# LSTM step on one core: in half 0, gates i and g closed and multiplied first, and forget moved into the scan as its multiplier

**Trace summary.** How to read it: one execution, slowest core, us unless ns; L and a number is a source line. 1 busy time by engine, 2 the same in 40 slices (tenths; PEclk the granted TensorE clock), 3 DMA queues, 4 the chain that set the end, 5 groups by cost and what they waited for, 6 DMA issues and landing times.

```text
span 478.8 us, 31908 instructions
## 1 busy us (share of the span) xinstructions
PE 464.7 (97%) x13133; PEld 422.4 (88%) x13146; DVE 382.0 (80%) x2794; ACT 272.0 (57%) x2122; POOL 7.8 (2%) x19
## 2 busy tenths in 40 slices
PE   8999999999999999999999999999999999999986
PEld 5989989989899898989989898898989989898885
DVE  7688788887787887788787787887788787787886
ACT  3656565565655656565565655656565565655553
POOL 6000000000000000000000000000000000000000
PEclk9999999999999999999999999999999999999999
DMA  7000000000000001010000001001000000000000
GB/s 232 15 5 3 5 27 3 15 17 4 26 5 26 4 5 27 3 27 4 14 16 4 26 5 27 3 5 27 3 27 4 15 16 4 15 5 16 3 5 25
DMA packets 5666, 8.62 MB, mean 18 GB/s; under 512 B 624, under 2 KB 5008, under 8 KB 5520
## 3 DMA queue, kind: packets, MB, share of 16 engines
q1 hardware_dynamic: 5312, 6.42, 4.6%
q10 hardware_dynamic: 208, 0.15, 0.1%
HBM read 4.48 MB, written 2.10 MB: 14 GB/s over the span
## 4 chain that ended last, share of the span: by engine, by line
PE 86%; ACT 5%; DVE 4%; issue 2%; DMA 1%; ACTq 0%; POOL 0%; POOLq 0%; DVEq 0%
PE ig_ps L886 33%; PE fo_ps L886 19%; PE ig_ps L787 7%; PE f_ps L886 7%; PE ig_ps L891 5%; PE fo_ps L787 4%; PE side_ps L805 3%; DVE H_hi L525 2%; PE f_ps L787 2%; ACT scan_in L352 2%; ACT so L356 2%; PE f_ps L891 1%; PE fo_ps L891 1%; DMA bias_rows<-in_L_cond_b_dram 1%; ACT tc L360 1%
## 5 line engine op out<-in xcount | busy, mean ns | idle before, releaser
L886 PE MATMUL ig_ps<-H_hi,wh_hi 128*128 128x32 f16 x2550 | 244.8, 180 | 0.0
L886 PE MATMUL ig_ps<-H_hi,wh_lo 128*128 128x32 f16 x2550 | 242.8, 180 | 0.0
L886 PEld LDWEIGHTS ig_ps<-H_hi,wh_hi 128*128 128x128 f16 x2550 | 166.3, 96 | 0.0
L886 PE MATMUL fo_ps<-H_hi,wh_hi 128*128 128x32 f16 x1020 | 158.6, 187 | 7.9 <-DVE H_hi L525 2.7
L886 PEld LDWEIGHTS ig_ps<-H_hi,wh_lo 128*128 128x128 f16 x2550 | 155.9, 96 | 0.0
L886 PE MATMUL fo_ps<-H_hi,wh_lo 128*128 128x32 f16 x1020 | 151.2, 180 | 0.0
L886 PE MATMUL ig_ps<-H_lo,wh_hi 128*128 128x32 f16 x1275 | 147.6, 176 | 0.0
L348 ACT ACTIVATE forget<-fo_ps 128x8 f32<-128x8 f32 x255 | 45.3, 178 | 174.2 <-PE fo_ps L891 174.2
L891 PE MATMUL ig_ps<-H_lo,wh_hi 128*128 128x8 f16 x1275 | 140.8, 167 | 0.0
L886 PEld LDWEIGHTS fo_ps<-H_hi,wh_hi 128*128 128x128 f16 x1020 | 84.4, 95 | 45.9 <-DVE H_hi L525 38.9
L352 ACT ACTIVATE scan_in<-ig_ps 128x16 f32<-128x16 f32 x510 | 99.9, 196 | 17.9
(11 more groups left out here) (154 smaller groups left out, 1191.8 us busy)
## 6 DMA issues: line engine op xcount, KB each, us to landing
out_dram<-o_sb SPq DMA_DIRECT2D x16, 128.0 KB, 2.3
x_in<-in_x_dram SPq DMA_DIRECT2D x15, 128.0 KB, 2.7
wh_sb<-in_L_cond_Wh_dram SPq DMA_DIRECT2D x2, 512.0 KB, 4.6
wx_sb<-in_L_cond_Wx_dram SPq DMA_DIRECT2D x2, 512.0 KB, 6.8
w_sb<-in_L_cond_weight_dram SPq DMA_DIRECT2D x1, 256.0 KB, 7.3
x_in<-in_x_dram ACTq DMA_DIRECT2D x1, 128.0 KB, 6.0
bias_rows<-in_L_cond_b_dram ACTq DMA_DIRECT2D x3, 4.0 KB
cond_sb<-in_cond_dram ACTq DMA_DIRECT2D x1, 8.0 KB
```

Source lines behind the costliest of these rows:

```text
L886: return nc.tensor.matmul(to[:, window, :], w[:, k, cols], part[k][:, s % WIN], start=False, stop=True, skip_group_check=True)
```

**Old kernel.**

| what | value |
|---|---|
| time, median of 3 runs (lowest to highest) | 480.57 us (480.47 to 482.36) |
| profiled execution: its own time / its span | 480.71 us / 478.8 us |
| PE busy | 464.7 us (97%), 13133 instructions |
| PE weight loads busy | 422.4 us (88%) |
| DVE busy | 382.0 us (80%), 2794 instructions |
| ACT busy | 272.0 us (57%), 2122 instructions |
| chain that ended last | PE 86%, ACT 5%, DVE 4%, issue 2%, DMA 1% |
| granted TensorE clock | full in every slice |

**Task.**

```python
xW = jnp.einsum('ntd,dk->ntk', x, Wx) + b
def step(carry, xw_t):
    prev_h, prev_c = carry
    a = xw_t + prev_h @ Wh
    i = jax.nn.sigmoid(a[:, :H])
    f = jax.nn.sigmoid(a[:, H:2 * H])
    o = jax.nn.sigmoid(a[:, 2 * H:3 * H])
    g = jnp.tanh(a[:, 3 * H:])
    next_c = f * prev_c + i * g
    next_h = o * jnp.tanh(next_c)
    return ((next_h, next_c), next_h)
...
x = x + lstm(x, h0=cond)
ys = y * scale                                   # y = cond
d = rsqrt(einsum('bi,io->bo', ys * ys, weight * weight) + EPS)
x = x + einsum('bsi,io->bso', x * ys[:, None, :], weight) * d[:, None, :]
```

**Modification.** In half 0, i and g are no longer written into the three-slot scan: ACT writes them into `gates0` as the first of its operations of a step, and DVE multiplies them out in one operation (`new0`), which puts the new term into the cells of the step before, between the old values. Forget of half 0 goes as every second element into `keep0`, whose other elements are zero, and the scan of half 0 (two elements per sequence) takes it as its multiplier; the product of forget and the old cell (`kept0`) is gone for half 0 and remains for half 1 (`kept1`). On PE, i and g of half 0 come ahead of forget in each group, so that i and g of half 0 are closed by the 20th and 21st product of a step (they were the 24th and 25th) and forget of the two halves by the 23rd and 25th (they were the 20th and 21st). The waits ahead of gate o are the same as before. `FILL` has other places and numbers.

```diff
-        forget = [sb(f"forget{q}", [P, KC, N]) for q in range(2)]
+        keep0 = [sb(f"keep0{q}", [P, 2 * N]) for q in range(2)]
+        forget1 = [sb(f"forget1{q}", [P, N]) for q in range(2)]
+        gates0 = [sb(f"gates0{q}", [P, 2, N]) for q in range(2)]
...
+        def cell_slot(t, h):
+            return cell_at(t, h)[:, 1:2 * N:2] if h == 0 else slot(cell_at(t, h), 2)
...
# ACT, step
+                act.wait_ge(ig_summed[0], t)
+                nc.scalar.activation(gates0[r][:], ig_ps[q][0][:, 0:2, s, :], ACT.Tanh,
+                                     scale=unscale_reg).then_inc(ig0_ready, 1)
                 for h in HALVES:
                     act.wait_ge(f_summed[h], t)
-                    nc.scalar.activation(forget[r][:, h], gate_f(q, h)[:, s, :], ACT.Sigmoid,
-                                         scale=unscale_reg).then_inc(forget_ready[h], 1)
-                for h in HALVES:
-                    act.wait_ge(ig_summed[h], t)
-                    nc.scalar.activation(gates_of(scan_in[r], h), ig_ps[q][h][:, 0:2, s, :], ACT.Tanh,
-                                         scale=unscale_reg).then_inc(cell1_terms if h == 1 else ig0_ready, 1)
+                    nc.scalar.activation(keep0[r][:, 1:2 * N:2] if h == 0 else forget1[r][:], gate_f(q, h)[:, s, :],
+                                         ACT.Sigmoid, scale=unscale_reg).then_inc(forget_ready[h], 1)
+                act.wait_ge(ig_summed[1], t)
+                nc.scalar.activation(gates_of(scan_in[r], 1), ig_ps[q][1][:, 0:2, s, :], ACT.Tanh,
+                                     scale=unscale_reg).then_inc(cell1_terms, 1)
...
# DVE
-            def kept(t):
-                r = t % 2
-                old = [cell_at(t - 1, h) for h in HALVES]
-                dve.wait_ge(forget_ready[0], t)
-                nc.vector.tensor_tensor(slot(scan_in[r][:, 0, 1], 2), forget[r][:, 0], slot(old[0], 2),
-                                        ALU.mult).then_inc(kept0_ready, 1)
...
+            def new0(t, to, made):
+                dve.wait_ge(ig0_ready, t + 1)
+                nc.vector.scalar_tensor_tensor(out=to, in0=gates0[t % 2][:, 1], scalar=1.0, in1=gates0[t % 2][:, 0],
+                                               op0=ALU.add, op1=ALU.mult).then_inc(made, 1)
+
+            def kept1(t):
                 dve.wait_ge(forget_ready[1], t)
-                nc.vector.tensor_tensor(slot(scan_in[r][:, 1, 1], 2), forget[r][:, 1], slot(old[1], 2),
+                nc.vector.tensor_tensor(slot(scan_in[t % 2][:, 1, 1], 2), forget1[t % 2][:], cell_slot(t - 1, 1),
                                         ALU.mult).then_inc(cell1_terms, 1)
...
+            def cell0(t):
+                old = cell_at(t - 1, 0)
+                dve.wait_ge(new0_ready, t)
+                nc.vector.tensor_tensor_scan(cell_at(t, 0)[:, 0:2 * N], keep0[t % 2][:], old[:, 1:2 * N + 1], 0.0,
+                                             ALU.mult, ALU.add).then_inc(c_ready[0], 1)
...
# DVE, step
-                    kept(t)
-                for h in HALVES:
-                    cell(t, h)
...
+                    new0(t, cell_at(t - 1, 0)[:, 2:2 * N + 1:2], new0_ready)
+                    kept1(t)
+                    cell0(t)
...
+                cell1(t)
...
# PE, recurrence
+                pe.wait_ge(o1_read, t)
                 pe.wait_ge(hi_made[0], t)
-                for h in HALVES:
-                    hi(F, h, 0)
-                    low_weight(F, h, 0)
-                pe.wait_ge(o1_read, t)
                 for gate in (G, I):
                     hi(gate, 0, 0)
                 for gate in (G, I):
                     low_weight(gate, 0, 0)
+                for h in HALVES:
+                    hi(F, h, 0)
+                    low_weight(F, h, 0)
                 pe.wait_ge(cell1_terms, 2 * t - 1)
                 hi(G, 1, 0)
...
                 pe.wait_ge(hi_made[1], t)
+                for gate in (G, I):
+                    hi(gate, 0, 1)
+                for gate in (G, I):
+                    low_weight(gate, 0, 1)
                 for h in HALVES:
                     hi(F, h, 1)
                     low_weight(F, h, 1)
-                for gate in (G, I):
-                    hi(gate, 0, 1)
                 pe.wait_ge(lo_made[0], t)
+                lo(G, 0, 0)
+                lo(I, 0, 0)
+                pe.wait_ge(lo_made[1], t)
+                last_product(G, 0)
+                last_product(I, 0).then_inc(ig_summed[0], 1)
+
                 for h in HALVES:
                     lo(F, h, 0)
-                for gate in (G, I):
-                    low_weight(gate, 0, 1)
-                pe.wait_ge(lo_made[1], t)
-                for h in HALVES:
                     last_product(F, h).then_inc(f_summed[h], 1)
-
-                for gate in (G, I):
-                    lo(gate, 0, 0)
-                last_product(G, 0)
-                last_product(I, 0).then_inc(ig_summed[0], 1)
-
                 hi(I, 1, 0)
```

More of the change, by code:

```diff
@@ L23 @@
 WARM_UPS = (7, 1, 3)
-FILL = {0: 5, 10: 3, 19: 7, 29: 13, 39: 8, 49: 8, 59: 9, 69: 8, 79: 13, 89: 6, 99: 5, 109: 13, 119: 8, 129: 7, 139: 9, 149: 8, 159: 13, 169: 6, 179: 5, 189: 13, 199: 8, 209: 7, 219: 9, 229: 8, 239: 13, 249: 10}
+FILL = {0: 3, 10: 13, 20: 6, 31: 13, 42: 5, 53: 7, 64: 10, 75: 6, 86: 8, 97: 7, 108: 9, 119: 8, 130: 5, 141: 11, 152: 7, 163: 4, 174: 13, 185: 6, 196: 5, 207: 13, 218: 4, 229: 7, 240: 11, 251: 9}
 def lstm_modulated_residual(
@@ L223, in lstm_modulated_residual @@
         forget_ready = [sem(f"forget_ready{h}") for h in HALVES]
-        kept0_ready = sem("kept0_ready")
+        new0_ready = sem("new0_ready")
         ig0_ready = sem("ig0_ready")
@@ L359, in step @@
                     act.wait_ge(c_ready[h], t + 1)
-                    nc.scalar.activation(tc[r][h], slot(cell_at(t, h), 2), ACT.Tanh,
+                    nc.scalar.activation(tc[r][h], cell_slot(t, h), ACT.Tanh,
                                          scale=0.5).then_inc(tc_ready[h], 1)
@@ L365, in first_gates @@
                 act.wait_ge(first_ig_summed[h], 1)
-                nc.scalar.activation(gates_of(scan_in[0], h), ig_ps[0][h][:, 0:2, 0, :],
+                nc.scalar.activation(gates0[0][:] if h == 0 else gates_of(scan_in[0], h), ig_ps[0][h][:, 0:2, 0, :],
                                      ACT.Tanh).then_inc(cell1_terms if h == 1 else ig0_ready, 1)
@@ L376, in first_tanh @@
                 act.wait_ge(c_ready[h], 1)
-                nc.scalar.activation(tc[0][h], slot(cell_at(0, h), 2), ACT.Tanh, scale=0.5).then_inc(tc_ready[h], 1)
+                nc.scalar.activation(tc[0][h], cell_slot(0, h), ACT.Tanh, scale=0.5).then_inc(tc_ready[h], 1)
             def first_o(h):
@@ L407, in _ @@
             nc.scalar.reg_load(unscale_reg, unscale[0:1, 0:1].bitcast(I32))
-            act.wait_ge(scan_set, 2 * 3)
+            act.wait_ge(scan_set, 2 * 4)
             act.wait_ge(state_set, 2)
@@ L451, in _ @@
                 nc.vector.memset(slot(scan_in[q][:, :, 1], 0), 1.0).then_inc(scan_set, 1)
+            for q in range(2):
+                nc.vector.memset(keep0[q][:], 0.0).then_inc(scan_set, 1)
             dve.wait_ge(condT_ready, 1)
@@ L493, in _, with cell1 @@
             dve.wait_ge(state_set, 5)
-            def kept(t):
-                r = t % 2
-                old = [cell_at(t - 1, h) for h in HALVES]
-                dve.wait_ge(forget_ready[0], t)
-                nc.vector.tensor_tensor(slot(scan_in[r][:, 0, 1], 2), forget[r][:, 0], slot(old[0], 2),
-                                        ALU.mult).then_inc(kept0_ready, 1)
+            def new0(t, to, made):
[3 more added lines that the diff above has]
+            def kept1(t):
                 dve.wait_ge(forget_ready[1], t)
-                nc.vector.tensor_tensor(slot(scan_in[r][:, 1, 1], 2), forget[r][:, 1], slot(old[1], 2),
+                nc.vector.tensor_tensor(slot(scan_in[t % 2][:, 1, 1], 2), forget1[t % 2][:], cell_slot(t - 1, 1),
                                         ALU.mult).then_inc(cell1_terms, 1)
[L506 to L517, removed]
+            def cell0(t):
[3 more added lines that the diff above has]
+                                             ALU.mult, ALU.add).then_inc(c_ready[0], 1)
+            def cell1(t):
+                dve.wait_ge(cell1_terms, 2 * t + 1)
+                nc.vector.tensor_tensor_scan(cell_at(t, 1), scan_in[t % 2][:, 1, 0], scan_in[t % 2][:, 1, 1], 0.0,
+                                             ALU.mult, ALU.add).then_inc(c_ready[1], 1)
             def hidden_hi(t, h):
@@ L654, in step @@
                 if t > 0:
-                    kept(t)
-                for h in HALVES:
-                    cell(t, h)
[L658 to L665, removed]
+                    new0(t, cell_at(t - 1, 0)[:, 2:2 * N + 1:2], new0_ready)
+                    kept1(t)
+                    cell0(t)
+                else:
+                    new0(0, cell_slot(0, 0), c_ready[0])
+                    dve.wait_ge(i_hi_ready, 1)
```

(7 more changed lines are left out.)

**Estimate beforehand.** A loop through all engines, with PE waiting for H_hi of half 0, was taken to bound the kernel. About 0.085 us later a step, over 255 steps, makes 22 us: 502.5 us, between 495 and 509.

**Outcome.** New time over old: 1.0797, so slower.

The changed kernel takes 519.38 us (median; 519.27 to 520.83), the kernel before 481.47 us in the same comparison (480.47 to 483.62): 37.9 us slower, ratio 1.0797, 95% interval 1.0767 to 1.0828. Over the 255 steps that take a hidden state from the step before, this is 0.149 us a step. The forecast was slower, 502.5 us between 495 and 509, so the loss is 1.7 times the 22 us that were predicted.

What follows compares the result with a forecast made beforehand.

Steps and rivals of the forecast that it cites:

- so tanh, H_hi and PE's next step come about 0.085 us later: End of the half 0 loop: late sigmoid of o, without slack, delays these by 0.085 us; over 255 steps 22 us.
- The predicted one: Gate o on PE: its products wait for forget of half 0 to be read, taken as 0.09 us later.
- The cell's way: Half 0 cell: i and g through ACT and new0; scan starts no earlier, with kept1 ahead some 0.07 us later.
- PE's side work fills some steps to their end: On PE: where side work fills it to the end of a step, its stall ahead of o costs the same.
- The other way to the end that was named: Forget's read and o products hide behind half-1 products: 0.02 us a step less, 475 us; faster by over 0.5%: 0.05.

**Why the prediction was right and wrong.**

The kernel became 37.9 us slower, and the main cause is two waits of PE on the loop from one H_hi of half 0 to the next. One was missed and cost 17.9 us; the other was predicted and, taken away alone, gives back 14.1 us.

The missed one is the larger, 0.075 us a step against 0.064 us when each was taken away alone. The change moved PE's wait for "o of half 1 read" onto the first product of a step, beside the wait for H_hi. No weight load in these traces holds more than one wait: a separate instruction of 0.051 us now stands ahead of the first one in each step, and as the two lines were written, that one holds the later signal, H_hi. PE's first weight load then came 0.284 us after H_hi began, where it came 0.220 us after it before, and the product another 0.03 us later. With the two wait lines in the other order, and nothing else, the changed kernel took 501.5 us instead of 519.4; with the wait moved the same way in the old kernel, that one took 499.5 us instead of 481.8. So this costs 17.7 to 17.9 us, 0.07 us a step.

The step of the prediction that failed is its "so tanh, H_hi and PE's next step come about 0.085 us later": it let PE's next step follow H_hi as it did before, and so had no term for the start of the step, which cost 0.07 us a step. The diff showed the moved wait; which of the two waits the separate instruction would hold, and its price, the rows read for the prediction did not show.

The predicted one held in its mechanism. Forget of half 0 closes three products later, gate o of half 0 has to wait for it to be read, and sigmoid of o, then tanh of the cell, then H_hi go along: 0.085 us a step was predicted. With the waits at the step's start put right, a step took 1.873 us against 1.789 us before, 0.084 us more, and the kernel 501.5 us against a forecast of 502.5. That the sum fits so closely is in part luck. Forget was read 0.10 us later (1.023 against 0.921), not 0.09, and there was some slack: in the old kernel tanh started 0.084 us after sigmoid of o, in the changed one 0.073 us, so tanh came only 0.089 us later. That gate o is the carrier was shown by exchanging the PSUM places of its two halves, so that half 0 waits for i and g to be read instead: 505.3 us, 14.1 us less than the changed kernel, tanh 0.07 us earlier in the step. The other 0.02 us of these 0.084 remain: with the halves exchanged and the two wait lines turned a step took 1.808 us against 1.789, and there the end of the scan and sigmoid of o hold tanh almost equally.

The cell's way came out as said in its direction: the multiplication of i and g on DVE gives back what the removed one saved; whether its neighbour in DVE's queue adds to that was not separated. The forecast had the scan start some 0.07 us later; with the start of the step put right it was 0.048 us later (1.378 against 1.330 us). With these two edits the kernel took 485.3 us, ratio 1.0069 (1.0050 to 1.0088) to the kernel before: the new way through the cell does not gain on the old one even then.

That PE's side work fills some steps to their end, and that a stall ahead of o costs the same there, was not borne out: in the old kernel PE's first load waited for H_hi in every step measured. What was true is that three steps of sixteen lost less to o: they took 1.815 us before and 1.874 with only the o wait left, 0.059 us more and not 0.085. In the old kernel PE waited in them for a late H_hi of half 1, by some 0.02 us more than elsewhere; in the changed kernel that H_hi is there in time. The other way to the end that was named, 475 us with forget's read hidden behind half 1's products, did not come: in each of the 255 steps of the changed kernel the first load of o came 0.135 to 0.158 us after the load ahead of it, where loads that wait for nothing follow by 0.025 us.

**What to carry to other kernels.**

When a reordering puts two waits ahead of one instruction of a loop, look in the compiled program at which of them the separate instruction holds, and write them so that it holds the one that comes first. When a product group is closed later, follow everything that waits for its bank to be read, not only its own result. Where a profile names one releaser for an instruction with two waits, compare the ends of both before believing it.

**What the runs showed of the hardware.**

A separate wait instruction on PE that holds the last signal put the first weight load 0.115 to 0.117 us behind the end of H_hi instead of 0.053 us (0.04 us until it starts, 0.051 us of its own, 0.026 us to the load), and the product 0.031 us behind the load instead of 0.004 us; net 0.072 to 0.075 us a step, in two kernels with different first products and different banks. The same two waits with the separate instruction on the early signal cost nothing that can be seen: 0.221 us from H_hi to the load, against 0.220 us with a single wait. Tanh of 128 x 8 values on ACT took 0.182 us where it read them from PSUM and 0.214 us where it read them from SBUF, in the same kernel.
